# Roots by batch, the next pair's maximum first, and bursts of unread matmuls at the borders of stages

## The chip, the core and the metric

The kernel runs on one core of one Trainium2 chip, as one program that starts with its inputs in HBM and ends with the result there. The metric is the device time of one execution in microseconds (us). The engines of the core are named as the profile names them: PE is TensorE (PEld its loads of the stationary operand), DVE is VectorE, ACT is ScalarE, POOL is GpSimd, SP is SyncE, which issues most DMAs. Each engine takes its own queue of instructions in order; they wait for one another by semaphores.

## The reference

The state x has 8 batches of 100 tokens of 256 features; the context has 8 batches of 361 rows. Eight layers follow one another, each on the layer norm of x, each added to x:

```
x = x + sim_attention(_layernorm(x), ctx)      # one head, similarity
x = x + gated_experts(_layernorm(x))           # 8 experts of 256x256, top 2 by distance
x = x + head64_attention(_layernorm(x), ctx)   # 16 heads of 64, softmax, own layer norm
x = x + ternary(_layernorm(x))                 # two ternary linears, a convolution of 3 between
x = x + softmax_attention(ctx, _layernorm(x))  # 16 heads of 16, masked
x = x + routed_2(_layernorm(x))                # 9 experts of 704, top 2
x = x + sigmoid_attention(_layernorm(x), ctx)  # 16 heads of 16
x = x + routed_3(_layernorm(x))                # 8 experts of 704, top 1
```

Of the gated experts the gate matters here: for each of the 8 experts a token's residual is the length of x less its projection on 64 directions; the residuals' softmax gives the weights, of which the two largest over 1/8 are kept and divided by their sum. The length is a square root, one for each token and expert.

## The kernel before

Every layer is a stage with a block of its own on all five engines; a stage ends when all of them have reached its end, PE's queue too. PE's results go to 8 PSUM banks of 512 columns, `ps[0]` to `ps[7]`. Between two stages stands the layer norm of class Norm (L177 to L217) for each batch: `begin` (statistics, DVE), `power` (POOL raises one number per token to -1/2), `finish` (DVE or POOL writes N), `turn` (PE transposes N, L211), `columns` (ACT copies it to NT).

Gated experts. PE projects each batch on the experts' directions (L751), multiplies back (L762), DVE multiplies the two (`product`, L842) and PE sums over the features with a column of halves (`lengths`, L770), four matmuls of two columns per batch. Two groups of GB = 4 batches then go through the gate together: DVE adds the squares of x and cuts at zero (`squared`, L850 and L852), POOL takes the roots as a power of 100x32 numbers (L729), DVE takes the least (`nearest`, L857 and L858), ACT the exponential (L933), DVE ranks and keeps (`shares`, L865 to L878, with the ranking of L679 to L685). From all weights come a flag (L810) and W, which PE turns (L813). `experts(0, q)` (L780, 16 matmuls of 512 columns for the first batch) are queued ahead of the flag. DVE adds the expert outputs by W (L884).

Head64 attention. 64 pairs of heads (8 batches of PB = 8 pairs). PE's round for pair p: scores(p+1) (L1092), the first head's turn of pair p-1 (L1100), a key projection of the next batch (L1071), the second head's turn, in some rounds a value (L1079) and a query (L1061) of the next batches, attend(p-2) (L1117), and once per batch project (L1127). For the last batch there are no keys and values of a next one. DVE's round is maximum(p) (L1179), value copies (L1172), normalise(p) (reciprocal L1184 and two multiplications L1188), attended(p-2) (L1194), a piece of preparation for the next stage, and in some rounds the residual, its layer norm and its addition to X. ACT makes the two exponentials of a pair (L1302) and copies its turns (L1309). PSUM for everything but the scores goes round four banks in the order of a list, `names`; an entry waits until the entry four before it has been read. The scores have two banks for each of two pairs in turn.

Ternary. Per batch PE turns the rounded input (L1407), projects (L1417), convolves (bias L1427, L1431, bf16 and f32), turns back (L1440) and projects back (L1449). Softmax attention: quads of four heads, scores (L1729), masked maximum on DVE (L1827), exponential on ACT (L1902), turns (L1737), attend (L1752) and project per batch. Routed stages (one function, FRONT is true for routed_2 and false for routed_3): router matmuls (L2309, 32 of 8 or 9 columns), ranking and counting on DVE with small matmuls (L2316 to L2335), gather of the chosen rows by an indirect DMA, and then tiles of 128 rows: turn (L2350), gate and up (L2357, 44 matmuls), down (L2394, 12). In routed_2 PE also computes keys and values of the sigmoid attention (`context`, L2295 and L2300). Sigmoid attention: query (L1997), scores (L2011), sigmoid on ACT, attend (L2025) from a V that POOL arranges (L1966 to L1976), project.

Of the kernel before, what the change touches and what calls it, by code (L numbers as in the profile page):

```python
# [144 lines left out]
def batches(body):  # L145

    for b in range(NB):
        body(b, b % 2, b // 2, b + 1 < NB)

# [538 lines left out]
def gated_experts(core, io):  # L688
# [7 lines left out]
    with Stage(core) as st:  # L696
# [16 lines left out]
        with st.block() as block:  # L713
# [8 lines left out]
            @block.gpsimd  # L722
            def _(pool):
                pool.memset(V2[:, :, :], 0.0).then_inc(v2_zeroed.sem, 1)
                st.clear(pool)
                for g in range(2):
                    group = slice(g * GB, (g + 1) * GB)
                    pool.wait_ge(d2_ready.sem, g + 1)
                    pool.tensor_tensor(R[:, group, :], R[:, group, :],  # L729
                                       core.half[:, 0:GB * E].rearrange("s (b e) -> s b e", e=E),  # L730
                                       ALU.pow).then_inc(root_ready.sem, 1)
                for b in range(NB):
                    norm.power(pool, b)
                    norm.finish(pool, b)

            @block.tensor
            def _(pe):
# [28 lines left out]
                def lengths(b):  # L766
                    pe.wait_ge(yv_ready.sem, b + 1)
                    for q in range(4):
                        at = (b % GB) * E + 2 * q
                        ins = pe.matmul(ps[4 + b // GB][0:S, at:at + 2], YV[b % 2][:, q, :], core.halves[:, :], start=True,  # L770
                                        stop=True)
                    ins.then_inc(r_psum.sem, 1)

                def experts(b, q):
                    if b > 0:
                        pe.wait_ge(ex_used.sem, 4 * b + q - 3)
                    elif q >= 2:
                        pe.wait_ge(d2_ready.sem, q - 1)
                    for k in range(KD):
                        ins = pe.matmul(ps[2 + q][0:S, :], NT[:, k, token(b)], w["We"][:, k, q * 512:(q + 1) * 512],  # L780
                                        start=k == 0, stop=k == KD - 1)
                    ins.then_inc(ex_psum.sem, 1)
# [43 lines left out]
            def _(dve):  # L826
# [19 lines left out]
                def squared(g):  # L846
                    r = R[:, g * GB:(g + 1) * GB, :]
                    dve.wait_ge(r_psum.sem, GB * (g + 1))
                    dve.wait_ge(xx_ready.sem, GB * (g + 1))
                    chain.step(dve.tensor_tensor(r, ps[4 + g][0:S, 0:GB * E].rearrange("s (b e) -> s b e", e=E),  # L850
                                                 wide(xx[:, g * GB:(g + 1) * GB], E), ALU.add))
                    dve.tensor_scalar(r, r, 0.0, None, ALU.max).then_inc(d2_ready.sem, 1)  # L852

                def nearest(g):
                    group = slice(g * GB, (g + 1) * GB)
                    dve.wait_ge(root_ready.sem, g + 1)
# [37 lines left out]
                for b in range(NB):  # L894
                    product(b)
                    if b == GB + 1:
                        squared(0)
                    if b == GB + 2:
                        nearest(0)
                shares(0)  # L900
                squared(1)
# [9 lines left out]
                for b in range(NB):  # L911
                    add(b)

            @block.scalar
            def _(act):
# [8 lines left out]

                for b in range(NB):
# [4 lines left out]
                for g in range(2):  # L930
                    group = slice(g * GB, (g + 1) * GB)
                    act.wait_ge(e_in.sem, g + 1)
                    act.activation(RW[:, group, :], R[:, group, :], ACT.Exp).then_inc(e_ready.sem, 1)  # L933
# [9 lines left out]
def head64_attention(core, io):  # L943
# [8 lines left out]
    with Stage(core) as st:  # L952
# [25 lines left out]
        for p in range(PAIRS + 4):  # L978
# [8 lines left out]
            names += [("o", b - 1)] if p >= PB and m == 3 else []  # L987
        order, free_at, act_n, dve_n = {}, [], 0, 0
        for name in names:
            order[name] = len(free_at)  # L990
            if name[0] in "qkt":
# [35 lines left out]
        with st.block() as block:  # L1027
# [26 lines left out]
            def _(pe):  # L1054
# [84 lines left out]
                for p in range(PAIRS + 4):  # L1139
# [20 lines left out]
                    if p >= PB and m == 3:  # L1160
                        project(b - 1)

            @block.vector
            def _(dve):
# [86 lines left out]
                for t in range(NKT):  # L1251
                    for c in range(2):
                        value(0, t, c)
                for p in range(PAIRS + 4):
                    b, m = p // PB, p % PB
                    if p < PAIRS:
                        maximum(p)
# [96 lines left out]
def ternary_ffn(core, io):  # L1354
# [8 lines left out]
    with Stage(core) as st:  # L1363
# [18 lines left out]
        with st.block() as block:  # L1382
# [17 lines left out]
            def _(pe):  # L1400
# [50 lines left out]

                turn(0)
# [7 lines left out]
                for i in range(NB + 3):  # L1460
# [10 lines left out]
                    if i >= 5:  # L1471
                        if i >= 6:
                            pe.wait_ge(norm.nt_ready.sem, i - 5)
                        norm.turn(pe, i - 5, ps[7])
                for b in range(NB - 2, NB):
                    pe.wait_ge(norm.nt_ready.sem, b)
                    norm.turn(pe, b, ps[7])
# [112 lines left out]
def head16_softmax(core, io):  # L1590
# [7 lines left out]
    with Stage(core) as st:  # L1598
# [66 lines left out]
        with st.block() as block:  # L1665
# [39 lines left out]
            def _(pe):  # L1705
# [231 lines left out]
def head16_sigmoid(core, io):  # L1937
# [6 lines left out]
    with Stage(core) as st:  # L1944
# [16 lines left out]
        with st.block() as block:  # L1961
# [24 lines left out]
            def _(pe):  # L1986
# [59 lines left out]
                query(0)  # L2046
                for b in range(NB):
# [16 lines left out]
                project(NB - 1)  # L2064
                norm.turn(pe, NB - 1, ps[1])
# [76 lines left out]
def routed_ffn(core, io, E, top, router, gu_name, down_name, rows_dram, table, soft):  # L2142
# [11 lines left out]
    with Stage(core) as st:  # L2154
# [53 lines left out]
        with st.block() as block:  # L2208
# [71 lines left out]
            def _(pe):  # L2280
# [30 lines left out]
                ins.then_inc(l_psum.sem, 1)  # L2311

# [12 lines left out]
                ins.then_inc(counts_psum.sem, 1)  # L2325

# [33 lines left out]
                for n in range(16, 4 * FRONT):  # L2360
                    context(n)
                turn(0)
# [36 lines left out]
                if norm:  # L2399
                    for b in range(NB):  # L2400
                        if b >= 4:
# [362 lines left out]
```

## Time and profile before

| | us |
|---|---|
| median of 3 runs | 1298.92 (1298.83 to 1298.93) |
| the profiled execution | 1306.33 |
| its span, first to last instruction | 1304.3 |
| PE busy / DVE / ACT / POOL | 1184.2 / 592.0 / 460.5 / 220.0 |
| mean granted clock of TensorE | 0.916 of full speed |

In the trace the stages begin about at: sim attention 0, gated experts 90.6, head64 208.3, ternary 608.2, softmax attention 692.4, routed_2 846.2, sigmoid attention 1077.1, routed_3 1160.9 us. The page's parts: busy time of each engine; the span in 40 slices, a digit for the busy share in tenths, and for PEclk the clock that the throttle granted; DMA queues; the chain of work that ended last; groups of like instructions with their busy time, mean duration and the idle time ahead of them; DMA issues. A granted clock of 1.00 is 2.4 GHz, one of 0.50 is 1.2 GHz. A busy PE is a PE with an instruction in it, at either clock.

### The profile page before, as it was taken

To read this page: it belongs to the slowest core of one execution; us is meant where nothing else is said; L and a number is where in the kernel's file an instruction comes from. 1 tells how busy PE (TensorE), PEld (TensorE's weight loads), DVE (VectorE), ACT (ScalarE), POOL (GpSimd) and SP (SyncE) were. 2 spreads that over 40 slices of the span, in tenths; PEclk is the share of its full clock that TensorE was granted. 3 is DMA by queue.
4 is the path that set the end of the run, shared out by engine and by line. 5 is a ranking of instruction groups with operands and counts; after the bars stand their busy time and mean duration, and the time that the engine had idled before them with its cause. 6 is when DMAs were issued, how large, how long until landed. Compare 5 with 4: busy or idle time off the path is not lost. (4 is left out here: it accounts for less than half of the span.)

```text
span 1304.3 us, 23389 instructions
## 1 busy us (share of the span) xinstructions
PE 1184.2 (91%) x8739; PEld 871.6 (67%) x8739; DVE 592.0 (45%) x1776; ACT 460.5 (35%) x1314; POOL 220.0 (17%) x296
## 2 busy tenths in 40 slices
PE   5989898999999999986998999799999979976998
PEld 3878344455555555555985777568999956656997
DVE  3543651455655665553664688542222252342222
ACT  1211002353344346431224689622222235621221
POOL 2132224000000000000121122102222225311221
PEclk8988899999999999965995699989999987977999
DMA  8414000000000000000003133058989510038991
GB/s 235 138 73 162 1 1 23 12 13 12 2 12 12 1 13 2 1 1 17 1 1 94 40 80 87 22 215 348 334 313 322 183 59 2 2 116 352 318 333 61
DMA packets 30912, 130.84 MB, mean 100 GB/s; under 512 B 5457, under 2 KB 10713, under 8 KB 25233
## 3 DMA queue, kind: packets, MB, share of 16 engines
q1 hardware_dynamic: 26994, 118.34, 25.9%
q0 software_dynamic: 3808, 11.01, 3.0%
q8 instruction: 71, 1.16, 0.4%
q14 instruction: 39, 0.32, 0.1%
HBM read 122.30 MB, written 7.05 MB: 99 GB/s over the span
## 5 line engine op out<-in xcount | busy, mean ns | idle before, releaser
L2357 PEld LDWEIGHTS psum<-XT,gu 128*128 128x128 f32 x1540 | 180.0, 195 | 3.4 <-issue 1.8
L2357 PE MATMUL psum<-XT,gu 128*128 128x128 f32 x1540 | 180.5, 278 | 1.2 <-ACT XT L2562 1.2
L1302 ACT ACTIVATE A<-psum,neg_max 100x361 f32<-100x361 f32 x128 | 72.0, 563 | 192.7 <-DVE neg_max L1179 192.7
L2516 DVE TENSOR_TENSOR H<-G,psum 128x256 f32<-128x256 f32 x70 | 29.5, 421 | 183.5 <-ACT G L2574 183.5
L2394 PE MATMUL psum<-wd,H 128*128 128x256 f32 x420 | 96.5, 380 | 0.0
L1100 PEld LDWEIGHTS psum<-ident,A 100*121 100x121 f32 x384 | 57.5, 197 | 49.9 <-DVE A L1188 28.5
L1079 PE MATMUL psum<-Wv,ctT 128*121 128x512 f32 x192 | 90.3, 597 | 0.0
L2574 ACT ACTIVATE G<-psum 128x256 f32<-128x256 f32 x70 | 26.8, 383 | 175.9 <-PE psum L2357 175.9
L1071 PE MATMUL psum<-ctT,Wk 128*128 128x361 f32 x256 | 88.6, 473 | 0.0
L1172 DVE COPY V<-psum 121x512 f32<-121x512 f32 x48 | 33.2, 692 | 112.4 <-PE psum L1079 112.3
L199 POOL TENSOR_TENSOR norm_rstd<-norm_mv,minus_half 100x1 f32<-100x1 f32 x56 | 32.1, 572 | 308.1 <-DVE norm_mv L192 305.3
L2394 PEld LDWEIGHTS psum<-wd,H 128*128 128x128 f32 x420 | 77.2, 191 | 8.9
L1737 PEld LDWEIGHTS psum<-ident,A 100*121 100x121 f32 x384 | 57.3, 212 | 29.1 <-ACT A L1902 19.7
L1737 PE MATMUL psum<-ident,A 100*121 100x100 f32 x384 | 72.2, 316 | 4.3 <-ACT A L1902 4.3
L1902 ACT ACTIVATE A<-A,neg_top 100x361 f32<-100x361 f32 x128 | 74.8, 588 | 0.0
L1827 DVE CUSTOM_DVE_ANT_0 A<-psum,mask 100x361 f32<-100x361 f32 x128 | 62.9, 530 | 16.9 <-PE psum L1729 15.3
L1100 PE MATMUL psum<-ident,A 100*121 100x100 f32 x384 | 68.1, 293 | 1.4 <-DVE A L1188 1.4
L1092 PE MATMUL psum<-Kt,Q 64*100 64x361 f32 x256 | 57.0, 523 | 11.0 <-ACT A L1302 10.7
L1117 PEld LDWEIGHTS psum<-AT,V 121*64 121x64 f32 x768 | 38.1, 147 | 38.0 <-ACT AT L1309 26.4
L217 ACT ACTIVATE NT<-psum 128x200 f32<-128x200 f32 x56 | 18.5, 337 | 122.7 <-PE psum L211 122.6
L1050 POOL TENSOR_TENSOR rstd<-mv,minus_half 100x1 f32<-100x1 f32 x8 | 4.4, 550 | 333.3 <-DVE mv L174 333.3
L780 PE MATMUL psum<-We,NT 128*100 128x512 f32 x128 | 60.1, 625 | 0.0
(345 smaller groups left out, 2110.9 us busy)
## 6 DMA issues: line engine op xcount, KB each, us to landing
gu<-in_gu SPq DMA_DIRECT2D x35, 1408.0 KB, 8.7
wd<-in_down SPq DMA_DIRECT2D x35, 768.0 KB, 7.6
ctT<-in_ctT SPq DMA_DIRECT2D x24, 363.0 KB, 3.6
V<-in_ctv SPq DMA_DIRECT2D x8, 726.0 KB
ctk<-in_ctk SPq DMA_DIRECT2D x8, 363.0 KB
gu<-in_ctT SPq DMA_DIRECT2D x8, 363.0 KB, 6.2
We<-in_We SPq DMA_DIRECT2D x1, 2048.0 KB
w<-in_w SPq DMA_DIRECT2D x2, 1024.0 KB, 13.7
```

The lines of the kernel that those rows point to most:

```text
L780: ins = pe.matmul(ps[2 + q][0:S, :], NT[:, k, token(b)], w["We"][:, k, q * 512:(q + 1) * 512], start=k == 0, stop=k == KD - 1)
L1071: ins = pe.matmul(unit(name)[:, 0:KV], w["Wk"][:, k, m * P:(m + 1) * P], ctT[b % 2][:, k, 0:KV], start=k == 0, stop=k == KD - 1)
L1079: ins = pe.matmul(unit(name)[0:KT, :], ctT[b % 2][:, k, t * KT:(t + 1) * KT], w["Wv"][:, k, 512 * c:512 * (c + 1)], start=k == 0, stop=k = ...
L1092: pe.matmul(ps[2 * (p % 2) + c][0:S, 0:KV], Q[b // HB][half, m, tokens], Kt[b % 2][half, m, :], start=True, stop=True).then_inc(s_psum.sem, 1)
L1100: ins = pe.transpose(unit(name)[0:KT, t * S:(t + 1) * S], A[n % 4][:, t * KT:(t + 1) * KT], core.ident[0:S, 0:S])
L1117: ins = pe.matmul(unit(name)[64 * c:64 * c + 64, 0:S], V[b % 2][:, t, at:at + 64], AT[(2 * p + c) % 4][:, t, :], start=t == 0, stop=t == N ...
L1302: act.activation(A[n % 4][:, 0:KV], ps[n % 4][0:S, 0:KV], ACT.Exp, bias=neg_max[:, n % 4:n % 4 + 1], accum_out=total[:, n % 4:n % 4 + 1]). ...
L1737: ins = pe.transpose(unit(name)[0:KT, t * S:(t + 1) * S], A[n % 16][:, t * KT:(t + 1) * KT], core.ident[0:S, 0:S])
L1827: dve.tensor_tensor_reduce(A[n % 16][:, 0:KV], ps[g][0:S, 0:KV], mask[b % 2][:, :], 1.0, LOWEST, ALU.mult, ALU.max, top[:, n % 16:n % 16 + ...
L1902: act.activation(A[n % 16][:, 0:KV], A[n % 16][:, 0:KV], ACT.Exp, bias=neg_top[:, n % 16:n % 16 + 1], accum_out=total[b % 2][:, m, c, g:g ...
L2357: ins = pe.matmul(out, weights[:, k, :], XT[t % 2][:, k, :], start=k == 0, stop=k == KD - 1)
L2394: ins = pe.matmul(ps[4 + t % 2][:, 0:D], H[t % 2][:, c, :], wd[t % NW][:, c, :], start=c == 0, stop=c == NC - 1)
```

## The change

In the gated experts the roots are taken batch by batch (eight powers of 100x8), so squares, PSUM banks and waits go by batch too; nearest(0) and shares(0) move up between the products, with the first group's exponential; the last batch's `finish` goes from POOL to DVE. In head64, DVE takes the maximum of pair p+1 ahead of normalise(p). A new function `spin` issues n bf16 matmuls of 512 columns, the identity by the identity repeated, to a bank that nobody reads afterwards. It is called: 20 times at the end of head64; in ternary 8 ahead of its first turn, 3 in each of its last three rounds and 4 before each of the last two turns; in softmax 4 after the first query and 8 after the first scores; in sigmoid 3 after the first query and 10 before the last turn; in the routed stages 8 (routed_2) or 16 (routed_3) behind the router matmuls, in routed_3 18 behind the counts and 22 before the first tile, in routed_2 4 before each turn from batch 2 on. That is 158 in all. The matrices that are computed stay the same.

```diff
+def spin(core, pe, bank, n):
+    for _ in range(n):
+        ins = pe.matmul(bank.rearrange("p (a c) -> p a c", a=4), core.identb[:, :], pair(core.identb[:, :], 4), start=True, stop=True)
+    return ins
...
-                for g in range(2):
-                    group = slice(g * GB, (g + 1) * GB)
-                    pool.wait_ge(d2_ready.sem, g + 1)
-                    pool.tensor_tensor(R[:, group, :], R[:, group, :],
-                                       core.half[:, 0:GB * E].rearrange("s (b e) -> s b e", e=E),
-                                       ALU.pow).then_inc(root_ready.sem, 1)
+                for b in range(NB):
+                    pool.wait_ge(d2_ready.sem, b + 1)
+                    pool.tensor_tensor(R[:, b, :], R[:, b, :], core.half[:, 0:E], ALU.pow).then_inc(root_ready.sem, 1)
                 for b in range(NB):
                     norm.power(pool, b)
-                    norm.finish(pool, b)
+                    if b < NB - 1:
+                        norm.finish(pool, b)
...
                 def lengths(b):
                     pe.wait_ge(yv_ready.sem, b + 1)
+                    if b >= 2:
+                        pe.wait_ge(d2_ready.sem, b - 1)
...
-                        ins = pe.matmul(ps[4 + b // GB][0:S, at:at + 2], YV[b % 2][:, q, :], core.halves[:, :], start=True,
+                        ins = pe.matmul(ps[4 + b % 2][0:S, 2 * q:2 * q + 2], YV[b % 2][:, q, :], core.halves[:, :], start=True,
...
                     elif q >= 2:
-                        pe.wait_ge(d2_ready.sem, q - 1)
+                        pe.wait_ge(d2_ready.sem, NB + q - 3)
...
+                def squared(b):
+                    dve.wait_ge(r_psum.sem, b + 1)
+                    dve.wait_ge(xx_ready.sem, b + 1)
+                    dve.tensor_scalar(R[:, b, :], ps[4 + b % 2][0:S, 0:E], xx[:, b:b + 1], 0.0, ALU.add,
+                                      ALU.max).then_inc(d2_ready.sem, 1)
...
                 for b in range(NB):
                     product(b)
+                    if b > 0:
+                        squared(b - 1)
                     if b == GB + 1:
-                        squared(0)
+                        nearest(0)
                     if b == GB + 2:
-                        nearest(0)
-                shares(0)
-                squared(1)
+                        shares(0)
+                squared(NB - 1)
                 nearest(1)
                 shares(1)
...
                     add(b)
+                norm.finish(dve, NB - 1)
...
+                unit_free(pe, ("x",))
+                spin(core, pe, unit(("x",)), 20).then_inc(unit_psum.sem, 1)
...
+                maximum(0)
                 for p in range(PAIRS + 4):
                     b, m = p // PB, p % PB
-                    if p < PAIRS:
-                        maximum(p)
+                    if p + 1 < PAIRS:
+                        maximum(p + 1)
...
+                spin(core, pe, ps[7], 8)
                 turn(0)
...
+                    if i == NB:
+                        pe.wait_ge(hp_ready.sem, 2 * NB)
+                    if i >= NB:
+                        spin(core, pe, ps[0], 3)
                 for b in range(NB - 2, NB):
+                    spin(core, pe, ps[0], 4)
...
                 query(0)
+                spin(core, pe, ps[6], 4)
...
                         scores(Q)
+                    if Q == 0:
+                        spin(core, pe, ps[6], 8)
...
                 query(0)
+                spin(core, pe, ps[6], 3)
...
                 project(NB - 1)
+                spin(core, pe, ps[2], 10)
                 norm.turn(pe, NB - 1, ps[1])
...
+                spin(core, pe, ps[7], 8 if FRONT else 16)
...
+                if not FRONT:
+                    spin(core, pe, ps[7], 18)
...
+                if not FRONT:
+                    spin(core, pe, ps[7], 22)
                 turn(0)
...
                     for b in range(NB):
+                        if b >= 2:
+                            spin(core, pe, ps[6], 4)
```

## Rows read from the trace of the kernel before

**Rows 1.** The page, parts 1, 2 and 5.

```profile
PE 1184.2 (91%) x8739; PEld 871.6 (67%) x8739; DVE 592.0 (45%) x1776; ACT 460.5 (35%) x1314; POOL 220.0 (17%) x296
...
PEclk8988899999999999965995699989999987977999
...
L1302 ACT ACTIVATE A<-psum,neg_max 100x361 f32<-100x361 f32 x128 | 72.0, 563 | 192.7 <-DVE neg_max L1179 192.7
```

**Rows 2.** Windows: us, busy time of each engine (instructions), granted clock, DMA share, GB/s.

```profile
572.00:595.00 23.00, 16.93 (x115) 12.19 (x112) 12.77 (x39) 8.10 (x26) 1.10 (x2) 0.60 0.00 1
...
608.00:621.00 13.00, 9.16 (x64) 8.61 (x65) 5.33 (x16) 3.39 (x7) 0.23 (x4) 0.50 0.13 42
698.00:741.00 43.00, 41.46 (x274) 29.11 (x275) 22.31 (x89) 24.54 (x75) 3.22 (x3) 0.52 0.29 76
741.00:790.00 49.00, 47.93 (x613) 34.77 (x612) 41.59 (x165) 44.13 (x140) 12.38 (x14) 1.00 0.31 79
...
1077.00:1096.00 19.00, 17.96 (x184) 12.33 (x184) 2.50 (x8) 8.62 (x18) 12.23 (x15) 0.51 0.01 2
...
1167.00:1185.00 18.00, 2.46 (x28) 1.88 (x28) 9.32 (x32) 0.02 (x1) 2.93 (x3) 0.50 0.85 324
```

**Rows 3.** PE's timeline, ternary: start, us, instruction (xcount), idle before it.

```profile
618.82 0.63 PE L1427 MATMUL psum<-bias,ones_b 96*100 96x512 bf16 x1
619.25 3.71 PE L1431 MATMUL psum<-w,HP 128*100 128x128 f32 x24
...
626.44 0.38 PE L1427 MATMUL psum<-bias,ones_b 96*100 96x512 bf16 x1
626.66 2.78 PE L1431 MATMUL psum<-w,HP 128*100 128x128 f32 x24
```

**Rows 4.** Groups by line, gated experts, 121 to 141 us.

```profile
L729 POOL TENSOR_TENSOR R<-R,half 100x32 f32<-100x32 f32 x2 | 10.9, 5445 | 31.9 <-DVE R L852 31.9
...
L682 DVE TENSOR_TENSOR above<-above,same 100x256 f32<-100x256 f32 x2 | 0.9, 426 | 0.1
...
L857 DVE TENSOR_REDUCE small<-R 100x4 f32<-100x32 f32 x2 | 0.4, 186 | 8.1 <-POOL R L729 8.1
```

**Rows 5.** PE's timeline in the gated experts, 96 to 147 us.

```profile
120.53 0.79 PE L770 MATMUL psum<-halves,YV 128*100 128x2 f32 x8
123.15 1.50 PE L770 MATMUL psum<-halves,YV 128*100 128x2 f32 x8 [1.84 <-DVE YV L842]
```

**Rows 6.** PE's waits in head64's body, 285 to 551: us, times, longest.

```profile
PE psum L1117 <- ACT AT L1309: 4.1, 5, 1.1
PE psum L1092 <- ACT A L1302: 3.7, 5, 1.4
```

**Rows 7.** PE's timeline in head64, its last full batch and its tail.

```profile
525.67 3.70 PE L1127 MATMUL psum<-Wo,OT 128*100 128x256 f32 x16
...
554.56 0.85 PE L1092 MATMUL psum<-Kt,Q 64*100 64x361 f32 x4 [1.37 <-ACT A L1302]
...
571.73 0.85 PE L1092 MATMUL psum<-Kt,Q 64*100 64x361 f32 x4
...
576.58 1.40 PE L1092 MATMUL psum<-Kt,Q 64*100 64x361 f32 x4 [2.52 <-ACT A L1302]
...
594.87 6.52 PE L1127 MATMUL psum<-Wo,OT 128*100 128x256 f32 x16 [0.62 <-DVE OT L1194]
609.80 0.35 PE L1407 MATMUL psum<-identb,Q 100*128 100x100 bf16 x2 [8.41 <-DVE Q L1493]
```

**Rows 8.** PE's timeline where sigmoid and routed_3 begin.

```profile
1086.71 0.90 PE L2025 MATMUL psum<-AS,V 121*32 121x100 f32 x16
...
1160.94 5.47 PE L2309 MATMUL psum<-Wr,NT 128*100 128x8 f32 x32 [0.68 <-PEq L1961]
...
1185.51 7.84 PE L2357 MATMUL psum<-XT,gu 128*128 128x128 f32 x44 [0.56 <-ACT XT L2562]
...
1196.00 5.08 PE L2357 MATMUL psum<-XT,gu 128*128 128x128 f32 x44
```

More of the change, by code:

```diff
@@ L767, in lengths @@
                     pe.wait_ge(yv_ready.sem, b + 1)
+                    if b >= 2:
+                        pe.wait_ge(d2_ready.sem, b - 1)
                     for q in range(4):
-                        at = (b % GB) * E + 2 * q
-                        ins = pe.matmul(ps[4 + b // GB][0:S, at:at + 2], YV[b % 2][:, q, :], core.halves[:, :], start=True,
+                        ins = pe.matmul(ps[4 + b % 2][0:S, 2 * q:2 * q + 2], YV[b % 2][:, q, :], core.halves[:, :], start=True,
                                         stop=True)
@@ L844, in product @@
                                       ALU.mult).then_inc(yv_ready.sem, 1)
[L846 to L852, printed above, removed]
+                def squared(b):
[3 more added lines that the diff above has]
+                                      ALU.max).then_inc(d2_ready.sem, 1)
                 def nearest(g):
                     group = slice(g * GB, (g + 1) * GB)
-                    dve.wait_ge(root_ready.sem, g + 1)
+                    dve.wait_ge(root_ready.sem, GB * (g + 1))
                     chain.step(dve.tensor_reduce(small[:, 0, group], R[:, group, :], AX.X, ALU.min))
@@ L923, in projected, with exponential @@
                                    ACT.Copy).then_inc(y_ready.sem, 1)
+                def exponential(g):
+                    group = slice(g * GB, (g + 1) * GB)
+                    act.wait_ge(e_in.sem, g + 1)
+                    act.activation(RW[:, group, :], R[:, group, :], ACT.Exp).then_inc(e_ready.sem, 1)
                 for b in range(NB):
@@ L929, in _ @@
                     act.activation(squares[:, :], N[:, b, :], ACT.Square, accum_out=xx[:, b:b + 1]).then_inc(xx_ready.sem, 1)
[L930 to L933, printed above, removed]
+                    if b == GB + 2:
+                        exponential(0)
+                exponential(1)
                 act.wait_ge(wt_psum.sem, 1)
@@ L987, in head64_attention @@
             names += [("o", b - 1)] if p >= PB and m == 3 else []
+        names += [("x",)]
         order, free_at, act_n, dve_n = {}, [], 0, 0
@@ L990, in head64_attention @@
             order[name] = len(free_at)
-            if name[0] in "qkt":
+            if name[0] == "x":
+                free_at.append((unit_psum, len(free_at) + 1))
+            elif name[0] in "qkt":
                 act_n += 1
```

## The prediction

> **What bounds the kernel now.** I read the page first: PE is busy 1184.2 of 1304.3 us [rows 1], so the kernel is a TensorE kernel and time can come out of it in two ways only, through the tenth in which PE waits, or through the speed at which it works. The clock row says that the second is not small: most slices show 8 or 9, but in slices 18, 19, 22 and 23 it is 5 or 6, and in 34 and 36 it is 7 [rows 1]. Asked by stretch, these are the borders of the stages: 0.60 at the end of head64 (572 to 595), 0.50 as ternary begins (608 to 621), 0.52 for the first 43 us of the softmax attention, 0.51 for the first 19 us of the sigmoid attention, and 0.50 while routed_3 chooses its tokens [rows 2]. 0.50 is TensorE at 1.2 GHz, 1.00 at 2.4 GHz. The reader is to see one thing more: from 698 to 741 PE is busy 41.46 of 43 us and still stands at 0.52, and from 741 to 790 the same loop runs at 1.00 with much the same busy share [rows 2]. So a PE that is nearly always busy can stay at 1.2 GHz for 43 us, and it can hold 2.4 GHz with the same loop once it is there.
>
> The chain of waits covers only the last few per cent of the span, so I went stage by stage through PE's timeline and the waits. In head64 ACT idles 192.7 us before its exponential, waiting for DVE's maximum [rows 1]; in the body (285 to 551) only 3.7 + 4.1 us of that reach PE [rows 6], but at the end, where no key or value matmuls are left to fill in, PE waits 1.37 and 2.52 us for one pair [rows 7].
>
> **What a burst matmul costs.** The nearest row is a bf16 matmul of 512 columns in the ternary stage: 0.22 us from its start to the next at full clock (626.44 to 626.66), 0.43 at half (618.82 to 619.25) [rows 3]. The diff adds 158, so 35 us of PE at full clock and 68 at half. Nobody reads their bank, so a burst costs nothing where PE was idle, and its overhang where it was not: PE takes its queue in order, and everything behind a burst waits for it.
>
> **Part by part,** gains as minus.
>
> *Roots by batch.* The two root calls of 32 columns take POOL 5.45 us each and DVE waits 8.1 us for them [rows 4]. A call of 8 columns costs between nothing and 5.45; I take a quarter and a bit, 1.5, since the call is long for its 32 columns. Then seven of the eight are hidden under the per-batch production, and the last is late by 1.5, not 5.45: about -4. Against it: shares(0), five DVE steps of 0.43 and some fourteen of about 0.19 [rows 4], together 4.8 us, now stands ahead of product(7). From product(6), done just before 120.53, it runs to 125; product(7) was done just before 123.15, and PE already waited 1.84 us for it [rows 5]. It will wait about 2.4 more, so experts(0) and behind it the flag matmul come later. The new wait in lengths(b) is for a squared(b-2) of one small DVE instruction, done a whole batch before; behind it are only the next batch's matmuls. That in experts(0, 2) and (0, 3) is for squared(6) and (7), done while quarters 0 and 1 run. W, and with it the adds, comes 2 to 4 earlier. The last normalisation moves from POOL to DVE for another -0.5. Taken: -3 (0 to -5).
>
> *Next pair's maximum first.* DVE's order becomes maximum(p+1), normalise(p), so the maximum runs while ACT makes the exponentials of p. maximum(p+1) waits for scores(p+1), which PE issues first in its round, and normalise(p) is wanted only in the round after. So normalise, queued behind it, has a PE round to spare. In the body this gives back the waits of [rows 6], 7.8, with the first pairs some 8: taken -8 (-3 to -11).
>
> The tail is worth more. A pair there is 2.33 us of PE at full clock (571.73 to the start of the wait, 576.58 - 2.52) [rows 7]. At 554.56 three such rounds and project(6) remain before 571.73: 3 x 2.33 + 3.70 = 10.7, where 17.2 were used: -6.5, and -1.4 for the wait before 554.56. From 571.73 to project(7) at 594.87 PE used 23.1; three full rounds and two without scores (1.5 each) are 10, but DVE has the residual and the scaling of batch 6 in between and I allow 14.6: -8.5. project(7) took 6.52 against 3.70 at full clock [rows 7]: -2.8. All of it is -19, if the clock holds once the waits are gone. If it falls as before, only the waits go and about -4 is left. Taken: -14 (-4 to -20).
>
> *The bursts behind head64 and ahead of ternary.* PE was idle from project(7)'s end, 601.4, to 609.80 [rows 7]. 20 + 8 of them are 6.2 us at full clock, in a gap of 8.4, so covered; at half 12, an overhang of 3.6. If they hold the clock, the 9.16 us of PE work between 608 and 621, all at 0.50 [rows 2], shrink towards half: -4.6 at most, taken -4 (+3.6 to -4.6).
>
> *Softmax.* The price lies in [rows 2]: 274 PE instructions in 43 us at 0.52, 613 in 49 at 1.00. At the second rate the 274 take 21.9, so the clock is worth up to -21 here; the first quad must still be filled through the mask, DVE and ACT, so -15. But the 4 and 8 bursts are followed by that filling, in which PE works on 32-row scores and waits, and after that by the loop that stayed at 0.52 for 43 us with no help. I take it that the clock falls again before the loop is full: taken -0.5 (+2.5, the 12 bursts at half on the path after a gap of a few us, to -18).
>
> *Routed_2 and the small bursts before turns.* One or two us of half-clock contexts and transposes saved, one or two of overhang: taken -1 (+3 to -4).
>
> *Sigmoid.* 17.96 us of PE at 0.51 between 1077 and 1096 [rows 2]. The first attend, 1086.71 [rows 8], waits for POOL, whose 12.23 us of work in the window no clock changes; only the 9.3 us behind it shrink. Taken -3 (+2 to -5).
>
> *Routed_3.* The router matmuls took 5.47 at half [rows 8]; the nearest loads-bound row, 8 matmuls of two columns, is 1.50 at half and 0.79 at full [rows 5], so they come to 2.8: -2.7. The first tile's 44 matmuls took 7.84 against 5.08 for a later tile [rows 8]: -2.8. The bursts of 16, 18 and 22 are 12.3 us at full in 18 - 2.46 = 15.5 us of idle PE [rows 2], and would be 24 at half. Taken: -5.5 (+5 to -6.5).
>
> Overhangs together: +1. The sum: -3 -8 -14 -4 -0.5 -1 -3 -5.5 +1 = -38. The profiled execution is 1306.3, 1304.3 of span and 2.0 around it, 7.4 above the median of 1298.9; a loss of clock in the same places makes no difference of more than a few tenths to a sum of 38. 1298.9 - 38 = 1261.
>
> **A rule that bears on it.** The trace row is the softmax one: PE busy 41.46 of 43 us at 0.52 [rows 2]. The Trainium skill, in "TensorE: Matmul & The Clock Gate", Part 1, holds that throttled is the default and sustained activity releases the throttle, idleness brings it back. By that rule these 43 us should have been at full clock long before their end, and the trace does not agree. For the coming kernel, by the rule the clock would stay up through the loop once a burst had raised it, -15 more; by the row it need not. The same page's Part 4 says of transposes that they don't count for the gate as other matmuls do, and the softmax loop is full of turns; no row here separates the two.
>
> **The rivals.**
> *B, the clock holds through softmax's first quads too.* For it: the loop holds 1.00 from 741 on [rows 2], so once there it can stay. Against it: the pipeline has to be filled first, with PE waiting. -15 more: 1246.
> *C, the bursts don't hold the clock where it was lost.* For it: PE waits on the true dependences after each burst. Then gated -3, body -8, tail -5, and the hidden bursts cost +1 or 2: about -15, 1284.
> *D, the other side: the bursts run at 1.2 GHz and hang over.* At 0.43 each [rows 3] the overhang is 3.6 behind head64, 2.5 in softmax, 24 - 15.5 = 8.5 in routed_3, and 3 + 2 in routed_2 and sigmoid: 20. It decides once the order's gain is under 20, as in C (15 to 16): 1304. Against it: in ternary the clock rose from 0.50 in the course of back-to-back matmuls [rows 2], and those at 626 ran at full speed [rows 3].
> *E, nothing comes of it:* the tail is bound by DVE's residuals and the clock by the waits, within 0.2%.
>
> **How the numbers follow.** Two runs of this kernel are told apart from about 0.2%, 2.6 us. Forecast A 0.45; B 0.23, the clock at least able to hold there; C 0.20; D 0.08; E 0.04. A alone spans 1252 to 1272, by the tail's bounds (+10, -6) and those of routed_3 and ternary. 8 times in 10: from below B, 1239, to C, 1286. A, B and C are faster, 0.88; E the same, 0.04; D slower, 0.08.
>
> **What would show it.** Right: a clock of 0.9 or more from 551 to the end of head64's tail, rounds of about 2.3 us there, ternary starting some 22 to 25 us earlier; its first matmuls at full clock; router matmuls near 2.8 us and a first tile of 44 near 5.1 in routed_3; the softmax quads still at 0.5 for tens of microseconds (A) or at 1.0 (B). Wrong: rounds of 4 us and more at 0.5 in the tail (C); PE busy with bursts when the work behind them is ready (D). In the gated stage the turn of W (L813) should be 2 to 4 us nearer to the stage's begin; if it isn't, the delayed product(7) has eaten the roots.

## The result, and the profile after

The changed kernel takes 1264.4 us (median of four runs, 1259.1 to 1268.2) against 1298.9: a ratio of 0.9732, 95% interval 0.9688 to 0.9776. The forecast was 1261, the range 1239 to 1286. The profiled execution took 1267.86 us with a span of 1266.1, so it is one of the slower two of the four, and is to be held against the 1306.33 of before: 38.5 us less, where the sum had 38. By medians it is 34.5 us less; the two profiled executions lie above their medians, by 7.4 us before and 3.5 now.

The page first, as in [rows 1]: busy time, the granted clock in 40 slices, and ACT's exponential with its wait for DVE's maximum.

```profile
PE 1189.8 (94%) x8897; PEld 866.4 (68%) x8897; DVE 594.0 (47%) x1781; ACT 467.1 (37%) x1314; POOL 221.0 (17%) x301
...
PEclk9999999999999999988995899899999998999999
...
L1319 ACT ACTIVATE A<-psum,neg_max 100x361 f32<-100x361 f32 x128 | 71.7, 560 | 17.3 <-DVE neg_max L1195 17.2
```

PE does 5.6 us more than before in 38 us less. Half speed has left most of the slices; slice 22, softmax, keeps it (5). By the mean clocks, 0.916 of 1304.3 us before and 0.959 of 1266.1 now, the time at 1.2 GHz has gone from (1 - 0.916) x 2 x 1304.3 = 219 us to 104. That alone would suggest that the bursts made the gain, by the clock. The length of each stage points elsewhere: 25 of the 38 us lie in head64, where no burst stands but the 20 at its end. The lengths are taken from the first instruction of one stage to the first of the next (of routed_3 to the first behind it) in each profile (us):

| profile of | sim | gated | head64 | ternary | softmax | routed_2 | sigmoid | routed_3 |
|---|---|---|---|---|---|---|---|---|
| before | 90.6 | 117.7 | 399.9 | 84.2 | 153.8 | 231.0 | 83.7 | 142.3 |
| after | 91.5 | 110.2 | 374.7 | 82.0 | 153.3 | 231.4 | 81.6 | 140.2 |
| forecast of the change | 0 | -3 | -22 | -4 | -0.5 | -1 | -3 | -5.5 |
| measured in this pair | +0.9 | -7.5 | -25.2 | -2.2 | -0.5 | +0.4 | -2.1 | -2.1 |

The tail of head64, PE's timeline, which answers to [rows 7]:

```profile
547.45 0.85 PE L1106 MATMUL psum<-Kt,Q 64*100 64x361 f32 x4
...
549.94 0.85 PE L1106 MATMUL psum<-Kt,Q 64*100 64x361 f32 x4 [0.16 <-ACT A L1319]
...
552.89 0.85 PE L1106 MATMUL psum<-Kt,Q 64*100 64x361 f32 x4 [0.16 <-ACT A L1319]
555.17 0.88 PE L1114 MATMUL psum<-ident,A 100*121 100x100 f32 x6 [1.43 <-DVE A L1204]
...
557.43 1.54 PE L1114 MATMUL psum<-ident,A 100*121 100x100 f32 x6 [0.71 <-DVE A L1204]
...
564.55 5.14 PE L1141 MATMUL psum<-Wo,OT 128*100 128x256 f32 x16 [0.71 <-DVE OT L1210]
569.52 4.48 PE L155 MATMUL psum<-identb 128*128 128x512 bf16 x20
576.54 2.41 PE L155 MATMUL psum<-identb 128*128 128x512 bf16 x8 [2.54 <-PEq L1041]
578.74 0.37 PE L1424 MATMUL psum<-identb,Q 100*128 100x100 bf16 x2
```

A round is now 2.5 us (547.45 to 549.94, as in the rounds ahead of it) where rounds of 3.6 to 5.6 stood; the last one with scores, from 552.89, is 4.5. What is left is another wait: PE waits 1.43 and 0.71 us for the multiplied A, behind the residual of batch 6 and its statistics on DVE, and 0.71 for OT. In the same stretch the clock falls, as the windows show (us, busy time of each engine, granted clock, DMA share, GB/s):

```profile
541.00:556.00 15.00, 12.70 (x104) 8.39 (x100) 10.97 (x36) 7.18 (x24) 1.10 (x2) 1.00 0.01 2
556.00:566.00 10.00, 8.57 (x65) 7.11 (x65) 3.98 (x12) 3.70 (x12) 0.00 (x0) 0.56 0.01 2
570.00:577.00 7.00, 4.46 (x22) 1.87 (x21) 4.86 (x19) 0.50 (x1) 1.33 (x6) 1.00 0.00 0
...
580.00:590.00 10.00, 8.31 (x75) 8.06 (x73) 3.31 (x8) 1.57 (x4) 0.00 (x0) 0.77 0.01 2
667.00:705.00 38.00, 36.22 (x258) 25.63 (x259) 19.18 (x75) 23.17 (x75) 3.22 (x3) 0.54 0.27 70
705.00:760.00 55.00, 54.00 (x673) 39.06 (x672) 45.80 (x180) 47.76 (x152) 12.62 (x14) 0.98 0.29 71
1043.00:1062.00 19.00, 18.77 (x211) 13.10 (x215) 2.94 (x10) 10.23 (x21) 13.78 (x19) 0.67 0.01 2
...
1130.00:1148.00 18.00, 13.37 (x82) 6.44 (x81) 8.03 (x30) 0.85 (x2) 2.93 (x3) 0.97 0.92 336
```

So half speed comes in the tail behind 556 and goes during project(7) (5.14 us instead of 3.70, not the 6.52 of [rows 7]). Ternary begins at 0.77 from 580 to 590, where 0.50 stood. Softmax is as I took it: 0.54 from 667 to 705, PE busy nearly all the while. Sigmoid is still at 0.67 in its first 19 us. Routed_3's token choice has changed most, from 0.50 to 0.97, and yet the stage is only 2.1 us shorter.

### The profile page after: what moved, and what is told of

It reads as the page before. It is cut to its first block and busy times, and to the rows that moved or that the text cites. A ratio compares the mean times of both kernels' runs of the same rounds, so it can differ in the third digit from the quotient of the medians.

```text
span 1266.1 us, 23727 instructions
## 1 busy us (share of the span) xinstructions
PE 1189.8 (94%) x8897; PEld 866.4 (68%) x8897; DVE 594.0 (47%) x1781; ACT 467.1 (37%) x1314; POOL 221.0 (17%) x301
## 5 line engine op out<-in xcount | busy, mean ns | idle before, releaser
L1326 ACT ACTIVATE AT<-psum 121x300 f32<-121x300 f32 x128 | 53.4, 417 | 123.4 <-PE psum L1114 123.4
L1114 PEld LDWEIGHTS psum<-ident,A 100*121 100x121 f32 x384 | 55.1, 188 | 49.0 <-DVE A L1204 23.8
L1319 ACT ACTIVATE A<-psum,neg_max 100x361 f32<-100x361 f32 x128 | 71.7, 560 | 17.3 <-DVE neg_max L1195 17.2
L1760 PEld LDWEIGHTS psum<-ident,A 100*121 100x121 f32 x384 | 56.6, 209 | 30.6 <-ACT A L1928 21.8
L1760 PE MATMUL psum<-ident,A 100*121 100x100 f32 x384 | 71.7, 313 | 5.1 <-ACT A L1928 5.1
L1114 PE MATMUL psum<-ident,A 100*121 100x100 f32 x384 | 65.3, 284 | 2.5 <-DVE A L1204 2.5
L225 ACT ACTIVATE NT<-psum 128x200 f32<-128x200 f32 x56 | 18.6, 337 | 117.8 <-PE psum L219 117.7
L1195 DVE TENSOR_REDUCE neg_max<-psum 100x2 f32<-100x722 f32 x64 | 57.8, 904 | 4.8 <-PE psum L1106 4.0
```

Source lines behind the costliest of these rows:

```text
L1114: ins = pe.transpose(unit(name)[0:KT, t * S:(t + 1) * S], A[n % 4][:, t * KT:(t + 1) * KT], core.ident[0:S, 0:S])
L1195: dve.tensor_reduce(neg_max[:, part], banks[:, :, 0:KV], AX.X, ALU.max, negate=True).then_inc(max_ready.sem, 1)
L1319: act.activation(A[n % 4][:, 0:KV], ps[n % 4][0:S, 0:KV], ACT.Exp, bias=neg_max[:, n % 4:n % 4 + 1], accum_out=total[:, n % 4:n % 4 + 1]). ...
L1326: act.activation(AT[n % 4][:, :, :], unit(("t", n))[0:KT, 0:NKT * S].rearrange("p (t s) -> p t s", t=NKT), ACT.Copy).then_inc(act_done.sem, 1)
L1760: ins = pe.transpose(unit(name)[0:KT, t * S:(t + 1) * S], A[n % 16][:, t * KT:(t + 1) * KT], core.ident[0:S, 0:S])
```

## The experiments

Every kernel was timed beside the kernel before on its own chip, so ratios are compared; the medians of the kernel before on the three chips used here were 1303.9, 1299.0 and 1300.8 us. The stage lengths come from one profile of each, that is from one execution.

**The order alone, and the bursts alone.** Three kernels: the changed one with every call of `spin` taken out, the kernel before with only those calls put in, and the kernel before with only the maximum moved.

```diff
# no_bursts, from the changed kernel
-        names += [("x",)]
...
-                spin(core, pe, unit(("x",)), 20).then_inc(unit_psum.sem, 1)
...
# max_first_only, from the kernel before
+                maximum(0)
...
-                    if p < PAIRS:
-                        maximum(p)
+                    if p + 1 < PAIRS:
+                        maximum(p + 1)
```

> The changed kernel without any of its 158 bursts; roots by batch and the maximum first stay. The state of a bank that nobody reads apart, the same is computed. Theory 1 (the order carries the gain: in the profile after, the gated experts are 7.5 us shorter and head64 25 us shorter, and the five stages that hold bursts only 6.5 together): 1265 to 1273, at most 9 us above the changed kernel. Theory 2 (the bursts hold the clock, and the order's gain hangs on them as well, my case C): about 1284, 20 us above the changed kernel.

> The kernel before with the 158 bursts; roots in two groups and the maximum in its old place. Theory 1 (order carries the gain): 1290 to 1295, since the bursts save some 5 to 7 us by themselves, and head64 and the gated experts last as before (400 and 118 us). Theory 2 (the bursts carry it): 1278 to 1284. Case D (they hang over where the clock is low): above 1301.

> The kernel before with the one edit that DVE takes the maximum of pair p+1 ahead of normalise(p). Theory 1: head64 24 to 26 us shorter, all else as before: 1272 to 1276. My prediction's two terms for it, body -8 and tail -14, would give 1277. If the tail needs the bursts to hold its clock (theory 2), head64 is 12 to 15 us shorter: 1284 to 1287.

Measured: no_bursts 0.978 (0.9742 to 0.9818) of the kernel before, 1274.4 us; bursts_only 0.9915 (0.9888 to 0.9942), 1296.0; max_first_only 0.9822 (0.9773 to 0.9871), 1281.6. The kernel before had 1303.9 on this chip, 5 more than where the expectations were worked out. So the maximum alone is worth some 22 us, about two thirds of the whole (1.78% of 2.68%), and in its profile head64 lasts 372.4 us (399.9 before) with no burst in the program. The bursts alone are worth 0.85%, 11 us, in the order of before (8 us by the medians), a little more than theory 1 had for them; head64 (399.9) and the gated experts (117.6) didn't move, ternary went to 79.2 and routed_3 to 138.1. The roots were not run alone: no_bursts and max_first_only, which differ by them and the moved `finish`, are 0.42% apart, 5.5 us (7 by the medians), and their intervals overlap. Theory 1 holds; case C's assumption that the tail can't do without bursts is wrong, and so is D's, that they lengthen the kernel. Beside the changed kernel, on one chip, the order was timed again:

> The changed kernel once more, beside the two below, on one chip. 1259 to 1268 as in its first runs, about 0.973 of the kernel before; its clock falls in the softmax rounds and at the borders again.

> The kernel no_bursts once more, beside the changed one: what the 158 bursts are worth with the new order. By its first runs 0.978 of the kernel before, so 4 to 9 us more than changed_again; my prediction's terms for the bursts, 4 + 0.5 + 1 + 3 + 5.5 less 1 of overhang, would make it 13.

Measured: 0.9756 (0.9703 to 0.981) and 0.9791 (0.9748 to 0.9834), 1265.4 and 1273.4 us. The medians are 8 us apart; one of the six executions of changed_again took 1279.0, the five others 1259.7 to 1268.0, and without it the distance is 10. By the ratios it is 4.6. All of this is short of the 13 of the prediction's terms, and the intervals overlap, so it is a size and not a proof.

**The softmax attention's first rounds.** Ten more bursts where the profile after loses its clock, at 669.8:

```diff
+                    if Q == 1:
+                        spin(core, pe, ps[6], 4)
                     if 2 <= Q <= QUADS + 1:
                         turn(4 * Q - 5)
                     if 1 <= Q <= QUADS:
                         turn(4 * Q - 4)
+                    if 1 <= Q <= 2:
+                        spin(core, pe, ps[6], 3)
```

> The changed kernel with 10 more bursts in the softmax attention: 4 behind the second query, and 3 in each of rounds 1 and 2 in the place of the attend that these two rounds lack. In the profile after, the granted clock falls at 669.8 us, in these rounds, and comes back at 707. Theory 1 (it is lost in the filling of the pipeline and can be held from there): the quads run at 1.00 from the first on and the kernel takes 14 to 19 us less than the changed one, 1246 to 1250. Theory 2 (the loop can't hold it without more work, wherever it starts): the clock falls one or two rounds later, 0 to 3 us less, or 1 more by the bursts' overhang.

Measured: 0.9615 (0.9581 to 0.9648), 1254.8 us; the changed kernel had 0.9732 and 0.9756, so the ten bursts are worth 10 us in medians, 15 or more by the ratios; the 1246 to 1250 of the expectation was not reached, on a chip whose kernel before was 5 us slower. The softmax stage takes 138.9 us instead of 153.3. Windows of its profile over the same rounds:

```profile
668.00:700.00 32.00, 31.54 (x366) 21.98 (x364) 25.55 (x100) 29.28 (x93) 5.02 (x5) 1.00 0.31 84
```

366 PE instructions in 32 us at 1.00 stand where 258 in 38 us at 0.54 stood. Theory 1 holds: the loop keeps the clock by itself once it has been carried over its two first rounds, and the price was the one that [rows 2] gave, -15. It isn't the luck of one execution: in the six profiles of kernels with these ten bursts the stage takes 138.6 to 140.6 us, in the seven without them 143.6 to 153.8.

The profile of changed_again adds something that no edit made. The changed kernel, unaltered, in the softmax stage:

```profile
671.00:685.00 14.00, 13.53 (x104) 9.27 (x97) 7.82 (x31) 8.87 (x29) 0.00 (x0) 0.51 0.15 44
685.00:700.00 15.00, 14.99 (x191) 10.89 (x190) 12.14 (x47) 13.54 (x43) 3.15 (x4) 1.00 0.35 87
```

Here the same instructions got full speed back at 685, after 14 us and not after 38; the stage took 143.6 us, 9.7 less than in the first profile, and the execution 1259.7 against 1267.9. That is the largest difference between the two profiles; the others are 3 us at most and of both signs. So these two executions of the changed kernel differ for the greater part by how soon that loop recovers. It isn't the only source of spread: more_borders below, whose loop is carried by the ten bursts, ran from 1239.7 to 1256.9.

**The other borders.** On top of softmax_rounds, bursts in five more waits, and then in head64's tail:

```diff
# more_borders
+                    if b == NB - 1:
+                        spin(core, pe, ps[7], 18)
                     lengths(b)
...
+                pe.wait_ge(norm.nt_ready.sem, NB - 2)
+                spin(core, pe, ps[7], 10)
                 turn(NB - 1)
...
+                    if Q == QUADS + 5:
+                        pe.wait_ge(masked.sem, 4 * QUADS)
+                        spin(core, pe, ps[0], 14)
...
-                    spin(core, pe, ps[7], 22)
+                    spin(core, pe, ps[7], 32)
...
                         norm.turn(pe, b, ps[b % 4])
+                    spin(core, pe, ps[6], 12)
# tail_bursts, on top of it
+                    if PAIRS - 1 <= p <= PAIRS:
+                        pe.wait_ge(exp_ready.sem, 2 * PAIRS - 2)
+                        spin(core, pe, ps[0], 4)
...
+                    if p == PAIRS + 3:
+                        spin(core, pe, ps[0], 3)
```

> The kernel softmax_rounds with bursts where its clock still falls: 18 in the 4.2 us that PE waits for product(7) in the gated experts, 10 before the last turn there, 14 before the last turn of softmax, 12 after the last turn of routed_2, and 32 in the place of the 22 ahead of the first tile of routed_3. Theory 1 (an idle PE at a border loses the clock, and a burst that just fills the wait keeps it): the router matmuls of routed_2 take 2.8 instead of 5.5 us, the first query of sigmoid 1.1 instead of 2.0, the first experts 7 instead of 9.9; 6 to 11 us less than softmax_rounds in all. Theory 2 (what is behind these borders waits for DMA, POOL and DVE anyway): 0 to 3 us less, though the clock is up.

> The kernel more_borders with 4 bursts before each of head64's rounds 63 and 64, and 3 ahead of its last projection, where PE waits 1.4, 0.7 and 0.6 us for DVE in the profile of softmax_rounds. If these waits lose the clock there: no stretch under 0.95 from 540 to the end of head64, head64 369 to 371 us, up to 4 us less than more_borders in executions that lost it, 1238 to 1246 in all. If the clock is lost there by chance or for other reasons: no change, 1240 to 1257 as more_borders, or 1 to 2 more by overhang.

Measured: more_borders 0.9605 (0.9557 to 0.9652), 1246.2 us; tail_bursts 0.9581 (0.9534 to 0.9628), 1242.6 us, the best of all. PE's timeline of tail_bursts, tail and head of routed_3:

```profile
553.66 0.88 PE L1118 MATMUL psum<-ident,A 100*121 100x100 f32 x6 [1.43 <-DVE A L1213]
...
555.27 1.04 PE L155 MATMUL psum<-identb 128*128 128x512 bf16 x4
556.15 0.78 PE L1118 MATMUL psum<-ident,A 100*121 100x100 f32 x6
...
561.09 3.67 PE L1145 MATMUL psum<-Wo,OT 128*100 128x256 f32 x16
```

```profile
1114.30 7.07 PE L155 MATMUL psum<-identb 128*128 128x512 bf16 x32
1122.05 0.44 PE L2397 MATMUL psum<-ident,rows_in 128*128 128x128 f32 x2 [0.68 <-DMA rows_in<-rows_dram,source]
1123.05 5.15 PE L2404 MATMUL psum<-XT,gu 128*128 128x128 f32 x44 [0.56 <-ACT XT L2614]
```

project(7) is at 3.67, the granted clock 1.00 from 540 to 571, and head64 lasts 369.6 us (374.7 after). But more_borders, without the tail's bursts, had a head64 of 369.5 in its own profile, so the tail's bursts are shown to be harmless there and not shown to be what kept the clock. In routed_3 the longer burst is the point: 32 of them end 0.68 us ahead of the gathered rows, and the first tile takes 5.15 us, in more_borders too. With 22, after which PE idled 2.82 us, it took 6.78. But the 22 don't always lose the clock. In the profile of bursts_only PE idled as long behind them, and the tile took 5.15 all the same:

```profile
1170.24 4.91 PE L155 MATMUL psum<-identb 128*128 128x512 bf16 x22
1177.85 0.44 PE L2377 MATMUL psum<-ident,rows_in 128*128 128x128 f32 x2 [2.70 <-DMA rows_in<-rows_dram,source]
1178.85 5.15 PE L2384 MATMUL psum<-XT,gu 128*128 128x128 f32 x44 [0.56 <-ACT XT L2593]
```

Of five profiles with the 22 this one kept it, and both with the 32 did; that the longer burst is surer is likely and not shown. Against softmax_rounds the two are 9 and 12 us less in medians and 1 and 4 by the ratios, whose intervals overlap: that they beat the changed kernel is clear, how much of it is the borders' is not. Of the stages with new bursts routed_2 gained most, 227.8 and 228.2 us against 232.0 in softmax_rounds; its router matmuls take 3.1 and 3.3 us there instead of 5.47. The first experts take 7.1 us (9.9 in softmax_rounds) and the first query of sigmoid 1.1 (2.0), as theory 1 had them. But sigmoid as a stage, 82.0, didn't gain from its higher clock (0.82 in its first 19 us): in these PE of tail_bursts waits 2.1 us for the V that POOL arranges, and in the same stretch of softmax_rounds it doesn't wait for it.

**Routed_3 without its three bursts.**

```diff
-                spin(core, pe, ps[7], 8 if FRONT else 16)
+                if FRONT:
+                    spin(core, pe, ps[7], 8)
...
-                    spin(core, pe, ps[7], 18)
...
-                    spin(core, pe, ps[7], 22)
```

> The kernel softmax_rounds without the 16, 18 and 22 bursts in routed_3. If they pay as I predicted (-5.5, of which some -2.7 comes from the burst at the end of sigmoid and stays): 2 to 3 us more, the first tile's 44 matmuls back at 7.8. If the rows' gather by DMA sets the first tile's time whatever the clock, and the 16 hang over the ranking, as the profile after suggests (routed_3 only 2 us shorter): within 1.5 us of softmax_rounds, either way.

Measured: 0.9649 (0.9612 to 0.9686), 1254.5 us, where softmax_rounds had 0.9615 and 1254.8: no difference that the intervals can tell. routed_3 took 140.8 us, with the bursts 140.6. PE's timeline, without and then after:

```profile
1112.05 3.24 PE L2341 MATMUL psum<-Wr,NT 128*100 128x8 f32 x32 [0.68 <-PEq L1991]
1119.76 0.50 PE L2350 MATMUL psum<-batch_picks,ones 100*100 100x8 f32 x2 [4.47 <-DVE batch_picks L2466]
...
1133.90 0.69 PE L2384 MATMUL psum<-ident,rows_in 128*128 128x128 f32 x2 [7.22 <-DMA rows_in<-rows_dram,source]
1135.15 6.72 PE L2391 MATMUL psum<-XT,gu 128*128 128x128 f32 x44 [0.56 <-ACT XT L2598]
```

```profile
1124.80 3.25 PE L2337 MATMUL psum<-Wr,NT 128*100 128x8 f32 x32 [0.68 <-PEq L1987]
1127.90 4.99 PE L155 MATMUL psum<-identb 128*128 128x512 bf16 x16
1132.73 0.26 PE L2345 MATMUL psum<-batch_picks,ones 100*100 100x8 f32 x2
...
1146.66 0.44 PE L2381 MATMUL psum<-ident,rows_in 128*128 128x128 f32 x2 [2.82 <-DMA rows_in<-rows_dram,source]
1147.66 6.78 PE L2388 MATMUL psum<-XT,gu 128*128 128x128 f32 x44 [0.56 <-ACT XT L2597]
```

The router matmuls are short in both (3.24 and 3.25, from 5.47 in [rows 8]): that gain belongs to the burst at the end of sigmoid; in the two profiles without any burst they took 5.23 and 5.25. From their start to the picks is 7.7 us without the bursts and 7.9 with them, since the 16 took 4.99 us where 16 x 0.22 = 3.5 were reckoned, and ended after the ranking. From router to the first tile is 23.1 us without, 22.9 with. And the tile itself is the same, 6.72 and 6.78. Softmax_rounds, from which the kernel differs by the three bursts alone, has 22.7 and 6.78. So in these profiles the three bursts, 56 of the 158, were worth nothing as they stood; in that of bursts_only, which kept the clock, the tile is 1.6 us shorter.

**shares(0) behind product(7) again.**

```diff
                     if b == GB + 1:
                         nearest(0)
-                    if b == GB + 2:
-                        shares(0)
                 squared(NB - 1)
+                shares(0)
                 nearest(1)
```

> The kernel softmax_rounds with shares(0) behind product(7) and squared(7) again, roots still by batch. My prediction charged 2.4 us of PE to its place ahead of product(7). If that delay is on the path: W up to 2 us earlier, the gated experts 1 to 3 us shorter. If the DVE chain sets the time of W (all of shares has to be done before it, wherever it stands): 0 to 1.5 us longer, since nearest(1) waits behind shares(0) instead of for the last root.

Measured: 0.9632 (0.9597 to 0.9668), 1252.1 us, no difference from softmax_rounds that these intervals can tell. The profile says more. PE's timeline, late_shares and after:

```profile
121.15 7.09 PE L787 MATMUL psum<-We,NT 128*100 128x512 f32 x16
...
133.19 0.38 PE L820 MATMUL psum<-ident,W 100*64 100x100 f32 x1 [4.39 <-DVE W L913]
```

```profile
126.49 1.49 PE L777 MATMUL psum<-halves,YV 128*100 128x2 f32 x8 [4.19 <-DVE YV L849]
127.84 8.46 PE L787 MATMUL psum<-We,NT 128*100 128x512 f32 x16
...
137.70 0.28 PE L820 MATMUL psum<-ident,W 100*64 100x100 f32 x1 [1.13 <-DVE W L914]
```

With shares(0) early PE waits 4.19 us for product(7), and W's turn comes 46.2 us into the stage (50.1 before); with it late there is no such wait, the experts start at once, and W's turn comes 43.6 us into the stage, though PE then waits 4.39 for it. That is earlier by 2.6, about the 2.4 that the prediction charged (3.5 earlier than in softmax_rounds). The stage as a whole takes 110.2 in both profiles. But the one after is a lucky one here: in the six other profiles with the same gated experts, softmax_rounds among them (112.8), the stage takes 112.7 to 113.4. So the late place may be worth some 2.5 us, within the 1 to 3 that were expected if the delay is on the path; one profile, and runs that don't tell the kernels apart, don't show it.

**Twice as many bursts.** Every one of the 158 doubled, to price an overhang.

> The kernel softmax_rounds with each of the original 158 bursts doubled, its own 10 as they are. It measures the overhang, the price of my case D. From the idle PE that the profile after leaves at each place, at 0.22 us each: head64's end +2, ternary +4, softmax +2.5, routed_2 +3, sigmoid +3, routed_3 +7: 18 to 24 us more than softmax_rounds. If bursts were nearly free wherever they stand: 0 to 6 us more. If a denser PE lost clock for it: more than 30.

Measured: 0.9803 (0.9766 to 0.9841), 1271.9 us: 17 us more than softmax_rounds in medians, 24 by the ratios, about the expected price; ternary took 83.5 us (79.2) and routed_3 148.5 (140.6). PE's timeline where it is paid, at head64's end and in routed_3:

```profile
571.38 8.80 PE L155 MATMUL psum<-identb 128*128 128x512 bf16 x40
580.50 3.61 PE L155 MATMUL psum<-identb 128*128 128x512 bf16 x16 [0.32 <-PEq L1041]
583.95 0.25 PE L1424 MATMUL psum<-identb,Q 100*128 100x100 bf16 x2
```

```profile
1121.52 9.72 PE L155 MATMUL psum<-identb 128*128 128x512 bf16 x32
1131.08 0.26 PE L2349 MATMUL psum<-batch_picks,ones 100*100 100x8 f32 x2
```

The turn of ternary waits for the end of the bursts here, and the picks, ready at about 4.5 us after the router, wait for 9.72. Here a burst is free inside a wait and costs its full length beyond it.

## Why the prediction was right

The time came out 3 us above the forecast, for reasons that are in the main those of the text: the order carries the gain, and softmax stays slow. That the total is so near is partly luck, since sizes were off both ways: in the two profiles the gated experts and head64 gave 7.7 us more than forecast, and all the rest together 7.4 less. Of the signs that were named, the shorter rounds and softmax at 0.5 came; a clock of 0.9 to the end of the tail (0.56 from 556 to 566) and a first tile near 5.1 did not. Nor are two runs of this kernel told apart from 2.6 us, as the text had it: the kernel before, within 0.3 us in its first four timed runs, ran from 1288.6 to 1309.2 on the three chips of the experiments.

*Next pair's maximum first* (-8 and -14). Right, and slightly small. To the start of scores(57) head64 took 342.6 us before and 332.3 after, -10.3 (forecast -8); from there to project(7) 44.0 and 30.4, -13.6, and behind it -1.4 more. The full clock through the tail, worth -19 in the text, didn't come: the stretch from 571.73 to project(7), reckoned at 14.6 us, is now 17.1 (547.45 to 564.55), and project(7) 5.14 for 3.70. The 5 us taken off for that, to -14, were about the right discount. ACT's 192.7 us of waiting for the maximum [rows 1] are 17.2 now.

*Roots by batch* (-3). Too small. A root of 8 columns took 1.64 us (1.5 reckoned), PE's wait for product(7) grew by 2.35 (2.4 reckoned), W's turn came 3.9 nearer to the begin of the stage (2 to 4). The rest, to -7.5, goes with the clock: PE now waits 1.13 us for W, where it had waited 4.39, and the 16 matmuls of the first experts took 8.46 us (9.62 before, 9.88 in softmax_rounds). In changed_again the stage took 112.7, -5, as in most profiles with these roots; so -5 is the better size, and 2.5 us in this profile go with the clock.

*The bursts ahead of ternary* (-4): -2.2 in the profile after, -5.0 in those of changed_again, softmax_rounds and bursts_only; the two of no_bursts have 84.2 and 84.9, as before. The 28 bursts fitted into the gap as reckoned. But 2.54 us of PE's wait lie between the 20 and the 8, at the change of stages, and in the profile after the clock was lost there for some us (0.77 from 580 to 590).

*Softmax* (-0.5). Right in size in this profile and in its reason: the clock fell in the filling. Case B, -15, is true of the loop, but needed ten bursts that the change doesn't have. The other profile shows that a part of B can come by chance. On the page of the Trainium skill that was weighed, "TensorE: Matmul & The Clock Gate", Part 1: 36.22 us of PE work in 38 at 0.54 again speak against the sentence that sustained activity releases the throttle, taken alone.

*Routed_3* (-5.5). The term that was mis-sized most: -2.1. The router's -2.2 is the burst's in the stage ahead, and of it 1.5 are left where the first tile's turn begins. The step that failed is "The first tile's 44 matmuls": 7.84 became 6.78, and 6.72 without the three bursts, 6.62 and 6.59 in the two profiles without any burst; so not even this 1.1 is shown to be theirs. PE idles 2.8 us behind the 22 until the rows are there, and in four profiles of five the tile ran at half speed in part. The gather itself also took longer: from the matmuls that give the source rows to the first tile's turn were 7.1 us before, 8.1 after, and 7.8 without the three bursts, beside a DMA share of 0.85 [rows 2] before and 0.92 after. Why the gather took longer was not tried.

*Sigmoid and routed_2* (-3 and -1): -2.1 and +0.4. Sigmoid's 2 us aren't shown to be the bursts': it takes 82.1 in both profiles without any, and some 86 in those of max_first_only, bursts_only and late_shares. The 8 bursts in routed_2 ran at 1.2 GHz in part (3.23 us instead of 1.8), behind a router at half speed (5.47 in both). The first context then took 2.61 us instead of 5.21, and the first tile's gate and up began 36.6 us behind the start of the router instead of 38.8. But in the tiles PE then waited 3.3 us for gathered rows (1.58 and 1.12 the longest) where it had waited 0.9, and by the last gate and up (195.3 and 195.2 us behind the router's start) nothing of the lead was left.

## What to carry to other kernels

Look first for the engine order in which a consumer's long step stands ahead of the next producer's step (here one reduction moved by one line was worth more than half of the gain), and only then for the clock. Here unread matmuls paid where the work behind them was PE's own, as in ternary and softmax; where that work waits for a DMA or another engine, as in sigmoid and in routed_3, little or nothing of them was left, and each one beyond the wait costs its 0.22 us or more. A loop that holds full speed once it has it may need help only in its first rounds: put the burst there, and read the clock of that stretch in more than one profile.

## What was not expected of the hardware

Two executions of one program differed by 8 us because a loop that was nearly always busy got full speed back after 14 us in one and after 38 in the other. And the bursts themselves were not always at full speed: 16 of them took 4.99 us in routed_3, 0.31 each, behind a router of 32 matmuls of 8 columns that had started at full speed and had PE busy without a gap. PE had idled 0.30 and 0.68 us ahead of the router; which of these lost the clock was not tried. And behind the same 22 bursts and a like wait, 2.6 to 2.8 us, the clock was kept once and lost four times.
